# Band expansion issued from ScalarE's DMA queue in the first phase, on a two-layer metaformer kernel

## The chip, the cores and the metric

The kernel runs on one core of a Trainium2 chip. The metric is device time in microseconds (us) of one execution, the median of several runs.

## What is computed

The input is 32 frames of 56 x 56 positions with 96 channels, four videos of eight frames. Layer 0 is a focal modulation block: two spatial depthwise convolutions (3x3, 5x5) and two over time (3, 5 taps) with gelu, gates, and projections. Layer 1 is a 5x5 depthwise convolution with a gate. Each is followed by a quantised feed-forward network (fp8 products, fp16 sums).

```python
xs = x @ w_f + b_f
q, ctx, gates = (xs[..., :C], xs[..., C:2 * C], xs[..., 2 * C:])
for l, k in enumerate([k_sp0, k_sp1]):
    ctx = gelu(dwconv2d(ctx, k))
    ctx_all = ctx_all + ctx * gates[..., l:l + 1]
...
out = q * mod * mod_t
```

## The kernel before

There are four videos. For each video the kernel goes through a row phase (`rows1`), a channel phase (`phase_b`), a second row phase (`rows2`) and a second channel phase (`phase_g`). The first row phase of the first video, from about 31 to 272 us of the trace, is the stretch that the change touches. It treats 28 pairs of image rows, one pair in a turn. Every engine has its own program for a turn; the order in it is written out by hand in `turn_first`, and engines meet only through semaphores.

In one turn SyncE (SP) loads a row pair (`load_x`, L431, into `a_x`) and stores the projected `q` (`store_q`, L435, to `q_scratch`). VectorE takes statistics, GpSimd scales, TensorE (PE) transposes the pair in two halves (`tr_a`, L563), and multiplies: `q` (L569, two halves), `s_ctx` (L576, two halves) and `t_ctx` (L584, two parts). ScalarE (ACT) moves results out of PSUM: `xT_a` (L820, the transposed halves), `q_out` (L832, two halves) and `xB_a` (L825, a reordered copy of the transposed pair). From turn 3 on PE also runs dummy matmuls (`warm`, L643), twelve in turn 3 and two in each later turn.

The depthwise convolutions of the channel phases are matmuls with banded matrices. Their diagonals hold the taps. A short strip of taps for each channel is built in SBUF and stored to DRAM (`strip_t`, `strip_s`). From it, DRAM-to-DRAM transfers write every row of a band as the same strip at a shifted offset (`band_t`, `band_s`). This expansion is cut into 24 parts (`band_part`), and a part is four transfers: one of `band_t` (L399, 16 x 32 x 288 words) and three of `band_s` (L415, two of 16 x 392 words and one of 16 x 26 x 392 words). `q = part // 4` counts groups of 16 channels; the channel phase first waits for all of them (`s_band`).

In the program before SP issues part k + 2 in its turn k, behind `load_x` and `store_q`. So SP's one queue carries loads, stores and band parts:

```python
def turn_first(k, f, a):
    a(load_x, k + 1)
    a(store_q, k - 2)
    if 0 <= k + 2 < 24:
        band_part(k + 2)
```

`load_x` of a pair waits until the pair three places earlier is transposed (`a_tr`), and `store_q` until `q_out` of its pair is done. TensorE's `tr_a` of a pair's first half waits for the second `q_out` of the pair before, since both use PSUM bank `Z`:

```python
if h == 0:
    after(pe, nA.normed, n + 1)
    after(pe, a_q_out, 2 * n)
```

Of the kernel before, what the change touches and what calls it, by code (L numbers as in the profile page):

```python
# [32 lines left out]
W = 56  # L33
# [4 lines left out]
TP = 128  # L38
# [6 lines left out]
TROW = TPITCH + TP  # L45
TSTRIP = TP - 1 + TROW
DEEP = 4
KC = 3 * POS
STRIP = KC + POS - 1
EDGES = {0: 0, 1: 1, W - 2: 3, W - 1: 4}  # L50
INNER = 2
GROUP = 16
STRIPS = 5
# [4 lines left out]
def after(eng, sm, value):  # L58

    if value > 0:  # L60
        eng.wait_ge(sm, START + value)
# [18 lines left out]
def metaformer(nc, x, w_f, b_f, w_ft, b_ft, k_sp0, k_sp1, k_t0, k_t1, w_h, b_h, w_ht, b_ht,  # L80
# [3 lines left out]
    strip_t = nc.dram_tensor("strip_t", (C, TSTRIP), F32).ap()  # L84
    strip_s = nc.dram_tensor("strip_s", (C, 3, STRIPS, STRIP), F32).ap()
    band_t = nc.dram_tensor("band_t", (C, TP, TROW), F32).ap()
    band_s = [nc.dram_tensor(f"band_s{i}", (C, W, KC + W), F32).ap() for i in range(2)]
# [102 lines left out]
    with ExitStack() as ctx:  # L190
        def sem(name):
            return ctx.enter_context(nc.semaphore(name))
# [14 lines left out]
        s_band = [sem(f"bands_built{q}") for q in range(C // GROUP)]  # L207
        s_bias1 = sem("gate_bias1_set")
        s_id, s_cw, s_centred = sem("identities_made"), sem("w_centred_mm"), sem("w_centred")
        s_load, s_zero, s_tap, s_strip, s_band1 = (sem(n) for n in ("w_loaded", "strips_zeroed", "taps_placed", "strips_stored", "bands1_built"))  # L210
# [82 lines left out]
        def after_G(eng, v):  # L293
            wait_all(eng, (g_out, C * v + C))
# [34 lines left out]
        def turns1(v, lead, tail, turn):  # L329

            def f(op, r, *h):
                if v > 0 and 0 <= r < R:
                    op(1, R * (v - 1) + r, *h)

            def a(op, r, *h):
                if v < VIDEOS and 0 <= r < R:
                    op(R * v + r, *h)
            for k in range(-lead, R + tail):
                turn(k, f, a)
# [22 lines left out]
        def _(sp):  # L362
# [28 lines left out]
            sp.wait_ge(s_strip, 32)  # L391

            sp.wait_ge(s_const, N_CONST)
            def band_t_part(q, part):

                n = TP // 4
                src = bass.AP(tensor=strip_t.tensor, offset=GROUP * q * TSTRIP + TP - 1 - n * part,
                              ap=[[TSTRIP, GROUP], [-1, n], [1, TROW]])
                sp.dma_start(band_t[GROUP * q:GROUP * q + GROUP, n * part:n * part + n, :], src).then_inc(s_band[q], 16)  # L399

            def band_s_part(i, done, lo, n, r):

                for w, count, strip in [(w, 1, EDGES[w]) for w in EDGES] + [(2, W - 4, INNER)]:
                    src = bass.AP(tensor=strip_s.tensor, offset=((3 * lo + i) * STRIPS + strip) * STRIP + POS - 1 - W * r - w,
                                  ap=[[3 * STRIPS * STRIP, n], [-1, count], [1, KC]])
                    sp.dma_start(band_s[i][lo:lo + n, W * r + w:W * r + w + count, :], src).then_inc(done, 16)

            def band_half_part(i, q, side):

                lo, mid = GROUP * q, W // 2  # L410
                edges = [(w, 1, EDGES[w]) for w in EDGES if w // mid == side]
                for w, count, strip in edges + [(max(2, mid * side), mid - 2, INNER)]:
                    src = bass.AP(tensor=strip_s.tensor, offset=((3 * lo + i) * STRIPS + strip) * STRIP + W - 1 - w,
                                  ap=[[3 * STRIPS * STRIP, GROUP], [-1, count], [1, KC + W]])
                    sp.dma_start(band_s[i][lo:lo + GROUP, w:w + count, :], src).then_inc(s_band[q], 16)  # L415

            def band_part(part):

                q, i, side = part // 4, part // 2 % 2, part % 2
                band_t_part(q, part % 4)  # L420
                band_half_part(i, q, side)

            def load_s(dst, i, k, done):

# [24 lines left out]
            def rows1(v):  # L449
                if v > 0:  # L450
                    after_G(sp, v - 1)

                def turn(k, f, a):
                    a(load_x, k + 1)
                    f(store_out, k - 2)
                    a(store_q, k - 2)

                def turn_first(k, f, a):
                    a(load_x, k + 1)
                    a(store_q, k - 2)  # L460
                    if 0 <= k + 2 < 24:
                        band_part(k + 2)

                def turn_last(k, f, a):
                    f(store_out, k)
                turns1(v, 8, 8, turn_first if v == 0 else turn_last if v == VIDEOS else turn)
# [309 lines left out]
        def _(act):  # L776
# [5 lines left out]
                nc.scalar.activation(w2q[l][:], ps[:, 2 * l + 1, 0:HB * C].rearrange("p (m c) -> p m c", m=HB), ACT.Copy, saturate=False).then_inc(s_quant, 1)  # L782

            act.wait_ge(s_bias1, 1)

            def sd_f(l, n):
                norm_sd(act, nF[l], n, eps_t)
# [58 lines left out]
            def rows1(v):  # L846
                if v > 0:
                    after_G(act, v - 1)
                if v < VIDEOS:
                    after(act, a_ones, 2 * v + 2)  # L850

                def turn(k, f, a):
                    a(xT_a, k - 1, 1)
                    f(y16, k - 1, 1)
                    f(h8, k, 0)
                    a(q_out, k - 1, 0)
                    a(sd_a, k + 1)
                    f(xT_f, k + 1, 1)
                    f(h16, k + 1, 0)
                    a(q_out, k - 1, 1)  # L860
                    a(xB_a, k - 1)
                    f(xT_f, k + 2, 0)
                    f(sd_f, k + 4)
                    f(y16, k, 0)
                    a(xT_a, k, 0)
                    f(h16, k + 1, 1)

                def turn_first(k, f, a):
                    a(q_out, k - 1, 1)
                    a(xT_a, k, 0)  # L870
                    a(sd_a, k + 1)
                    a(xT_a, k, 1)
                    a(q_out, k, 0)
                    a(xB_a, k)

                def turn_last(k, f, a):
                    f(h8, k + 2, 0)
                    f(sd_f, k + 5)
                    f(h16, k + 3, 0)
                    f(xT_f, k + 4, 0)  # L880
                    f(y16, k + 1, 1)
                    f(xT_f, k + 4, 1)
                    f(h16, k + 3, 1)
                    f(y16, k + 2, 0)
                turns1(v, 8, 8, turn_first if v == 0 else turn_last if v == VIDEOS else turn)
# [461 lines left out]
```

## Time and profile before

| what | us |
| --- | --- |
| median of 3 runs | 4160.95 |
| lowest and highest run | 4159.97, 4163.74 |
| the profiled execution | 4160.61 |
| its span in the trace | 4159.0 |
| PE busy in the span | 3885.2 (93%) |
| ACT busy in the span | 3098.9 (75%) |

The span is the time from the first to the last instruction in the trace; 1.6 us of the execution lie around it. Times in rows are us from the start of the span. "SPq" is the issue of a DMA on SP's queue, from when the queue's engine takes it up until it is free for the next; the data moves outside of that row. The busy time of PE is modelled, so a PE that shows as busy all the time may still have small holes.

### The profile page before, as it was taken

The numbers are of one execution on the slowest core, as the hardware profiler recorded it, in microseconds if no ns is written. First come the engines' busy times: TensorE is split into PE (matmuls) and PEld (weight loads), VectorE is DVE, ScalarE is ACT, GpSimd is POOL, SyncE is SP. The second block draws the span as 40 slices with busy tenths as digits, with TensorE's granted clock in tenths as the row PEclk, the third lists the DMA queues.
The fourth block names the chain that finished last, engine by engine and source line by source line (L and its number), as shares of the span: only waits on it lengthen the run. The fifth ranks groups of instructions, "written<-read, shape, count | busy, mean of one in ns | idle before, by whom it ended". The sixth has DMA issues, their size and how long they took to land. (4 is left out here: it accounts for less than half of the span.)

```text
span 4159.0 us, 104845 instructions
## 1 busy us (share of the span) xinstructions
PE 3885.2 (93%) x28408; PEld 3389.7 (82%) x28408; DVE 3137.6 (75%) x8872; ACT 3098.9 (75%) x6238; POOL 2196.9 (53%) x2354
## 2 busy tenths in 40 slices
PE   5999999988999999989899999998899999998977
PEld 4779988877778998879678998887777899787955
DVE  2446658978995666997996665897899566699788
ACT  2457759965997776994898775996599777699477
POOL 1125545666654553666664554566655455366665
PEclk9999999988999999989999999998999999998955
DMA  6945538324445552215344554332444555331512
GB/s 187 264 126 140 140 104 215 80 76 108 120 115 135 139 139 76 78 51 130 100 121 124 139 140 105 80 78 74 109 118 117 134 139 139 77 77 51 133 44 57
DMA packets 591959, 475.98 MB, mean 114 GB/s; under 512 B 357450, under 2 KB 570059, under 8 KB 591563
## 3 DMA queue, kind: packets, MB, share of 16 engines
q1 hardware_dynamic: 591658, 472.16, 43.2%
q8 instruction: 166, 2.72, 0.3%
q14 instruction: 135, 1.10, 0.1%
HBM read 392.16 MB, written 125.27 MB: 124 GB/s over the span
## 5 line engine op out<-in xcount | busy, mean ns | idle before, releaser
L718 PE MATMUL ps<-b_sx,b_w 112*112 112x216 f32 (+1 forms) x4608 | 932.0, 352 | 40.0 <-DMA b_w<-band_s 30.2
L718 PEld LDWEIGHTS ps<-b_sx,b_w 112*112 112x112 f32 x4608 | 820.3, 179 | 79.7 <-issue 41.6
L322 POOL TENSOR_TENSOR f_x<-f_xn,st_rstd 112x768 fp8e5<-112x768 f32 x224 | 345.9, 1544 | 646.4 <-DVE st_rstd L314 326.3
L803 ACT ACTIVATE f_h<-ps 128x1344 f16<-128x1344 f32 x448 | 575.2, 1284 | 41.3 <-PE ps L544 35.6
L318 POOL TENSOR_TENSOR f_xn<-spat,stats 112x768 f32<-112x768 f32 x224 | 515.8, 2303 | 167.1 <-DVE stats L300 164.2
L1283 POOL TENSOR_TENSOR p2t<-g2t,second 128x196 f32<-128x196 f32 x384 | 230.5, 600 | 579.7 <-ACT g2t L942 579.1
L718 PE MATMUL ps<-g1s,b_w 112*112 112x216 f32 (+1 forms) x2304 | 488.9, 348 | 0.0
L1155 DVE TENSOR_REDUCE second<-ps 112x224 f32 (+1 forms) x384 | 150.4, 392 | 432.7 <-ACT ps L944 432.7
L808 ACT ACTIVATE f_h<-f_h 128x1344 fp8e5<-128x1344 f16 x336 | 444.6, 1323 | 0.0
L718 PEld LDWEIGHTS ps<-g1s,b_w 112*112 112x112 f32 x2304 | 401.8, 176 | 15.4
L544 PE MATMUL ps<-f_xT,w1q 96*128 96x448 fp8e5 x1344 | 372.6, 390 | 41.5 <-ACT f_h L803 40.8
L552 PE MATMUL ps<-w2q,f_h 128*112 128x96 fp8e5 x5376 | 393.4, 229 | 17.1 <-ACT f_h L808 11.1
L300 DVE BATCH_NORM_STATS2 stats<-spat 112x6 f32<-112x192 f32 x1344 | 386.4, 348 | 9.7 <-POOL f_x L322 7.8
L962 ACT ACTIVATE ps<-ps,cols 112x224 f32<-112x224 f32 x384 | 196.0, 510 | 261.8 <-PE ps L718 261.8
L1035 DVE TENSOR_SCALAR f_h<-f_h,b1q 128x448 f16<-128x448 f16 x1344 | 383.6, 339 | 9.0 <-ACT f_h L803 8.9
L552 PEld LDWEIGHTS ps<-w2q,f_h 128*112 128x112 fp8e5 x5376 | 366.1, 147 | 27.3 <-ACT f_h L808 20.5
L1311 POOL TENSOR_TENSOR b_sx<-second,d_mr 112x224 f32<-112x224 f32 x384 | 294.4, 768 | 142.4 <-DVE ps L1193 141.7
L944 ACT ACTIVATE ps<-ps 112x224 f32<-112x224 f32 x384 | 128.3, 334 | 283.3 <-PE ps L718 283.3
L537 PEld LDWEIGHTS ps<-ident,f_x 112*96 112x96 fp8e5 x1792 | 168.2, 136 | 176.5 <-issue 138.6
L1049 DVE TENSOR_TENSOR spat<-spat,f_y 112x384 f32<-112x384 f32 x448 | 291.7, 652 | 0.3
L322 POOL TENSOR_TENSOR a_x<-a_x,st_rstd 112x768 f32<-112x768 f32 x112 | 166.9, 1490 | 226.7 <-DVE st_rstd L314 226.7
L798 ACT ACTIVATE f_xT<-ps 96x448 fp8e5<-96x448 f32 x448 | 239.7, 535 | 44.3 <-PE ps L537 44.3
(110 smaller groups left out, 9317.7 us busy)
## 6 DMA issues: line engine op xcount, KB each, us to landing
b_w<-band_s SPq DMA_DIRECT2D x1536, 73.5 KB
b_w<-band_s SPq DMA_DIRECT2D x384, 147.0 KB, 2.2
b_wt<-band_t SPq DMA_DIRECT2D x384, 144.0 KB, 2.2
a_x<-in_x_dram SPq DMA_DIRECT2D x112, 336.0 KB, 3.4
q_scratch<-second SPq DMA_DIRECT2D x112, 336.0 KB, 3.6
second<-q_scratch SPq DMA_DIRECT2D x112, 336.0 KB, 3.2
c_x<-in_x_dram SPq DMA_DIRECT2D x224, 168.0 KB, 2.4
out_dram<-spat SPq DMA_DIRECT2D x112, 336.0 KB, 3.2
```

The source lines that it names most:

```text
L300: op = nc.vector.bn_stats(stats[:, s.slot + n % 2, i, :], src[:, 2 * i:2 * i + 2, :].rearrange("p t c -> p c t"))
L318: nc.gpsimd.tensor_tensor(dst, src, wide(moment(s.slot + n % 2, 1)), ALU.subtract).then_inc(s.centred, 1)
L322: nc.gpsimd.tensor_tensor(dst, src, wide(st_rstd[:, s.slot + n % 2, :]), ALU.mult, **cast).then_inc(s.normed, 1)
L544: mm = nc.tensor.matmul(ps[:, m, 0:HALF], w1q[l][:, 128 * m:128 * m + 128], f_xT[:, half(h)], start=True, stop=True)
L552: mm = nc.tensor.matmul(ps[0:POS, F_Y, C * j:C * j + C], f_h8[:, h, m, POS * j:POS * j + POS], w2q[l][:, m, :], start=(m == 0), stop=(m == ...
L718: mm = nc.tensor.matmul(o[:, :, lo:hi], w[:, POS * (1 - off):POS * (2 - off)], rhs(lo + off, hi + off), start=(i == 0), stop=(i == 2))
L798: nc.scalar.activation(f_xT[:, half(h)], ps[0:C, F_TR, 0:HALF], ACT.Copy, saturate=False).then_inc(sF[l].xT, 1)
L803: nc.scalar.activation(f_h16[:, h], ps[:, 0:HB, 0:HALF], ACT.Copy).then_inc(sF[l].h16, 1)
L808: nc.scalar.activation(f_h8[:, h], f_h16[:, h], ACT.Copy, saturate=False).then_inc(sF[l].h8[h], 1)
L1035: op = nc.vector.tensor_scalar(f_h16[:, h, m, :], f_h16[:, h, m, :], b1q[l][:, m:m + 1], 0.0, ALU.add, ALU.max)
L1049: nc.vector.tensor_tensor(x_half(n, h), x_half(n, h), f_y[:, h], ALU.add).then_inc(sF[l].out, 1)
L1311: nc.gpsimd.tensor_tensor(g_x[:, (j + 3) % DEEP], xn1[:, :, :, bass.ds(k + 3, 1)].rearrange("p t k o -> p t (k o)"), d_mr[:], ALU.subtract ...
```

## The change

SP no longer issues band parts in the first phase. ScalarE's program waits once for the stored strips, and its turn k of the first phase begins with part k + 3. The 96 transfers, their sizes and the semaphores that they raise are the same.

```diff
@@ sync
             def turn_first(k, f, a):
                 a(load_x, k + 1)
                 a(store_q, k - 2)
-                if 0 <= k + 2 < 24:
-                    band_part(k + 2)
@@ scalar
             act.wait_ge(s_bias1, 1)
+            act.wait_ge(s_strip, 32)
+
+            def band_t_part(q, part):
...
+                act.dma_start(band_t[GROUP * q:GROUP * q + GROUP, n * part:n * part + n, :], src).then_inc(s_band[q], 16)
+
+            def band_half_part(i, q, side):
...
+                    act.dma_start(band_s[i][lo:lo + GROUP, w:w + count, :], src).then_inc(s_band[q], 16)
...
                 def turn_first(k, f, a):
+                    if 0 <= k + 3 < 24:
+                        band_part(k + 3)
                     a(q_out, k - 1, 1)
                     a(xT_a, k, 0)
                     a(sd_a, k + 1)
```

Lines behind the removed part have other numbers in the changed kernel: `q_out` is L831 there, `xB_a` L824, `xT_a` L819, and the transfers of a part are L768 and L777.

On SP's engine, two turns in the steady part of the phase stood so before:

```order
L431 DMA a_x<-in_x_dram 112x8x96
L435 DMA q_scratch<-second 96x896
L399 DMA band_t<-strip_t 16x32x288
L415 DMA band_s<-strip_s 16x392 x2
L415 DMA band_s<-strip_s 16x26x392
L431 DMA a_x<-in_x_dram 112x8x96
L435 DMA q_scratch<-second 96x896
```

and now, with the start of the phase ahead of them:

```order
L390 DMA strip_s<-p_strip_s 96x6705
L409 DMA a_x<-in_x_dram 112x8x96 x4
L413 DMA q_scratch<-second 96x896
L409 DMA a_x<-in_x_dram 112x8x96
L413 DMA q_scratch<-second 96x896
```

The loads of the first pairs follow the strips directly, and no part stands between a store and the next load.

On ScalarE's engine, one steady turn before, with the semaphores that each row waits for (`a_q_mm` is raised by `q`, `a_t_mm` by `t_ctx`, `a_s_mm` by `s_ctx`, `a_transposed` by `tr_a`):

```order
L832 ACTIVATE second<-ps 96x448 [waits a_q_stored0,a_q_mm]
L825 ACTIVATE a_xB<-a_xT 96x8x7x16 [waits a_t_mm,a_xT_ready]
L832 ACTIVATE second<-ps 96x448 [waits a_q_mm]
L820 ACTIVATE a_xT<-ps 96x448 [waits a_s_mm,a_xB_ready,a_q_mm,a_transposed]
L309 ACTIVATE st_rstd<-stats,cols 112x8 [waits a_stats]
L820 ACTIVATE a_xT<-ps 96x448 [waits a_s_mm,a_xB_ready,a_q_mm,a_transposed]
```

and the same turn now:

```order
L831 ACTIVATE second<-ps 96x448 [waits a_q_stored0,a_q_mm]
L824 ACTIVATE a_xB<-a_xT 96x8x7x16 [waits a_t_mm,a_xT_ready]
L768 DMA band_t<-strip_t 16x32x288
L777 DMA band_s<-strip_s 16x392 x2
L777 DMA band_s<-strip_s 16x26x392
L831 ACTIVATE second<-ps 96x448 [waits a_q_mm]
L819 ACTIVATE a_xT<-ps 96x448 [waits a_s_mm,a_xB_ready,a_q_mm,a_transposed]
L309 ACTIVATE st_rstd<-stats,cols 112x8 [waits a_stats]
L819 ACTIVATE a_xT<-ps 96x448 [waits a_s_mm,a_xB_ready,a_q_mm,a_transposed]
```

The four issues of a part stand between `xB_a` and the second `q_out` of a pair.

At the start of the phase ScalarE's engine now has three whole parts ahead of its first square root, and a fourth ahead of the first `xT_a`; before there was none. The last of the three and the fourth read:

```order
L768 DMA band_t<-strip_t 16x32x288
L777 DMA band_s<-strip_s 16x392 x2
L777 DMA band_s<-strip_s 16x26x392
L309 ACT_TABLE_LOAD
L309 ACTIVATE st_rstd<-stats,cols 112x8 [waits a_stats]
L768 DMA band_t<-strip_t 16x32x288
L777 DMA band_s<-strip_s 16x392 x2
L777 DMA band_s<-strip_s 16x26x392
L819 ACTIVATE a_xT<-ps 96x448 [waits a_transposed]
```

The first pair's square root and transposed copy have thus moved behind twelve and sixteen DMA issues.

## Rows read from the trace of the kernel before

**Rows 1.** The page, its first line.

```profile
span 4159.0 us, 104845 instructions
```

**Rows 2.** Windows: stretch, length, busy of each engine, clock, DMA share, GB/s.

```profile
83.20:219.50 136.30, 136.30 (x830) 98.72 (x829) 60.10 (x162) 57.39 (x108) 26.45 (x18) 1.00 0.93 262
219.50:272.00 52.50, 52.50 (x331) 38.85 (x330) 21.91 (x56) 22.12 (x42) 8.82 (x6) 1.00 0.29 78
```

**Rows 3.** Timeline of one steady turn: start, length, engine, line, operation.

```profile
147.30 0.82 PE L584 MATMUL ps<-wft,a_xB 97*128 97x99 f32 x6
...
149.12 0.54 ACT L832 ACTIVATE second<-ps 96x448 f32<-96x448 f32 x1 [1.08 <-PE ps L569]
...
149.56 0.94 ACT L825 ACTIVATE a_xB<-a_xT 96x896 f32<-96x896 f32 x1
...
149.80 0.96 PE L569 MATMUL ps<-a_xT,wf 97*96 97x448 f32 x2
...
150.60 0.94 PE L576 MATMUL ps<-wf,a_xT 97*112 97x99 f32 x8
150.60 0.77 PEld L576 LDWEIGHTS ps<-wf,a_xT 97*112 97x112 f32 x7 [0.20 <-issue]
150.80 0.54 ACT L832 ACTIVATE second<-ps 96x448 f32<-96x448 f32 x1 [0.31 <-PE ps L569]
...
151.46 0.36 PEld L563 LDWEIGHTS ps<-ident,a_x 112*96 112x96 f32 x4
151.49 0.56 PE L563 MATMUL ps<-ident,a_x 112*96 112x112 f32 x4
```

**Rows 4.** Timeline of SP's queue over the same turn.

```profile
144.16 0.57 SPq L399 DMA_DIRECT2D band_t<-strip_t  x1
144.77 1.92 SPq L415 DMA_DIRECT2D band_s<-strip_s  x3
147.49 0.32 SPq L431 DMA_DIRECT2D a_x<-in_x_dram  x1
151.37 0.33 SPq L435 DMA_DIRECT2D q_scratch<-second  x1
```

**Rows 5.** Issues by line, first phase: length ns min/median/max; who waited for L431.

```profile
L399 SPq DMA_DIRECT2D band_t<-strip_t x24: 567/568/2060, 31.4 to 212.3; - x24
L415 SPq DMA_DIRECT2D band_s<-strip_s x72: 533/592/2346, 32.1 to 214.7; - x72
...
  DVE stats L300: 20.8, 3
```

**Rows 6.** Timeline of SP's queue: first, longest and last steady part.

```profile
83.57 0.57 SPq L399 DMA_DIRECT2D band_t<-strip_t  x1
...
175.07 3.54 SPq L415 DMA_DIRECT2D band_s<-strip_s  x3
...
212.32 0.57 SPq L399 DMA_DIRECT2D band_t<-strip_t  x1
```

**Rows 7.** Timeline of the start of the phase.

```profile
31.41 0.69 SPq L399 DMA_DIRECT2D band_t<-strip_t  x1
...
41.24 3.78 SPq L415 DMA_DIRECT2D band_s<-strip_s  x3
...
42.97 1.28 ACT L309 ACT_TABLE_LOAD   x1 [16.70 <-DVE stats L300]
...
47.56 0.54 ACT L820 ACTIVATE a_xT<-ps 96x448 f32<-96x448 f32 x1 [2.99 <-PE ps L563]
...
50.09 1.81 PE L569 MATMUL ps<-a_xT,wf 97*96 97x448 f32 x2 [0.95 <-ACT a_xT L820]
```

**Rows 8.** Window in that start.

```profile
40.00:44.00 4.00, 0.00 (x0) 0.00 (x0) 1.15 (x4) 1.03 (x1) 0.00 (x0) 1.00 1.04 299
```

**Rows 9.** Matmuls before the dummies; a window of the last phase.

```profile
66.50 0.95 PE L563 MATMUL ps<-ident,a_x 112*96 112x112 f32 x4
...
3992.00:4004.00 12.00, 10.79 (x76) 7.92 (x76) 10.69 (x30) 9.95 (x16) 7.35 (x4) 0.50 0.24 59
```

More of the change, by code:

```diff
@@ L393, in _ @@
             sp.wait_ge(s_const, N_CONST)
[L394 to L399, printed above, removed]
             def band_s_part(i, done, lo, n, r):
@@ L406, in band_s_part @@
                     sp.dma_start(band_s[i][lo:lo + n, W * r + w:W * r + w + count, :], src).then_inc(done, 16)
[L408 to L421, printed above, removed]
             def load_s(dst, i, k, done):
@@ L784, in _, with band_part @@
             act.wait_ge(s_bias1, 1)
+            act.wait_ge(s_strip, 32)
+            def band_t_part(q, part):
+                n = TP // 4
+                src = bass.AP(tensor=strip_t.tensor, offset=GROUP * q * TSTRIP + TP - 1 - n * part,
+                              ap=[[TSTRIP, GROUP], [-1, n], [1, TROW]])
+                act.dma_start(band_t[GROUP * q:GROUP * q + GROUP, n * part:n * part + n, :], src).then_inc(s_band[q], 16)
+            def band_half_part(i, q, side):
+                lo, mid = GROUP * q, W // 2
+                edges = [(w, 1, EDGES[w]) for w in EDGES if w // mid == side]
+                for w, count, strip in edges + [(max(2, mid * side), mid - 2, INNER)]:
+                    src = bass.AP(tensor=strip_s.tensor, offset=((3 * lo + i) * STRIPS + strip) * STRIP + W - 1 - w,
+                                  ap=[[3 * STRIPS * STRIP, GROUP], [-1, count], [1, KC + W]])
+                    act.dma_start(band_s[i][lo:lo + GROUP, w:w + count, :], src).then_inc(s_band[q], 16)
+            def band_part(part):
+                q, i, side = part // 4, part // 2 % 2, part % 2
+                band_t_part(q, part % 4)
+                band_half_part(i, q, side)
             def sd_f(l, n):
```

## The prediction, made before the changed kernel ran

> **What bounds the kernel now.** I first took the windows over the first phase, since only there does the change touch anything; the rest of the span of 4159.0 us [rows 1] keeps its program. In the stretch in which parts are issued PE is busy for all of 136.30 us, at granted clock 1.00, while the 16 DMA engines are busy for 0.93 of it; in the next stretch, which has the same turns without parts, PE is again busy throughout and the DMA share is 0.29 [rows 2]. Then the timeline of one turn. The first `t_ctx` row ends at 148.12, `q` at 150.76, `s_ctx` at 151.54, and the load of weights for the next pair's transposes starts at 151.46 [rows 3]. PE goes from one block to the next with no hole. ScalarE waits for it, not the reverse: its second `q_out` starts 0.04 us after PE's `q` ends.
>
> There is one place where PE is only just not waiting. `tr_a` needs the second `q_out` (150.80 + 0.54 = 151.34), and its weights start 0.12 us later, which is 0.09 us after the previous ones could end (150.60 + 0.77 for the loads of `s_ctx`). So whatever delays this `q_out` delays PE by the same amount, in every turn, and all that follows on PE in order (dummies, `t_ctx`, `q`) slides with it. Between the first issue of the first steady part and that of the last lie 128.75 us and 17 turns, 7.57 us each [rows 6]; there are 18 such parts.
>
> **What it removes.** SP loses 24 parts. A part costs its queue 0.57 + 1.92 and a gap, 144.16 to 146.69, so 2.53 us [rows 4]. The load behind it starts at 147.49, 0.8 us after the part is issued, because it waits for `tr_a`; the store starts at 151.37, 0.03 us after `q_out`. SP was therefore late for neither. Only at the start did somebody wait for a load: VectorE, three times, 20.8 us in all [rows 5]. In the steady turns the gain is nothing. What hides the loads is the three buffers of `a_x`.
>
> The Trainium skill, in "DMA: Bandwidth & Descriptors", section "Issuing engines are not separate DMA queues", says the same of bandwidth: transfers issued by different engines share the 16 DMA engines, and only the sequencer's issue time is saved. By that rule alone the change would gain at most issue time. The trace agrees that this issue time is not waited for.
>
> **What it adds in a steady turn.** ScalarE has to issue the four transfers between `xB_a` and the second `q_out`. No row shows a DMA issued by ScalarE, so I bound it from SP's rows: 2.53 us without back-pressure, and the start by three cases.
>
> - Early: the issues wait for nothing but what stands ahead of them in the program, and `xB_a` is handed on while the engine still works. Its last unmet wait is for `t_ctx`, done at 148.12 [rows 3]. That engine does take instructions ahead: `xB_a` starts at 149.56, 0.10 us before `q_out` ends at 149.66. I allow 0.15 us to get from that wait to the first issue, 148.27, and end at 150.80. The second `q_out` has to be handed over after that, some 0.1 us, so it starts at about 150.95 in place of 150.80. That is 0.15 us per turn.
> - Middle: the issues begin when `xB_a` starts, 149.56. They end at 152.09, 1.4 us late.
> - Late: they begin when `xB_a` ends, 150.50. They end at 153.03, 2.3 us late.
>
> I take the early case. The sum: 18 x 0.15 = 2.7 us.
>
> The Trainium skill has a rule that bears on this choice: "Perfetto Trace Analysis", section "DVE / Act Engine Instruction", says that an activation is pushed into a wait queue and the sequencer is then free for the next instruction. With it the early case holds; without it the late one could. No row here shows it for a DMA.
>
> **Back-pressure.** A part's issue is not always 2.53 us. Of the 18 steady parts, twelve are within 0.1 us of it; the others are longer, the longest 4.15 us (0.57 and then 3.54 from 175.07 [rows 6]). Summed over all 18 from the rows of the queue, the excess is 5.2 us. On SP it fell into spare time; on ScalarE it falls straight on `q_out`. The DMA share stays about the same (0.93), so I expect excess of the same kind; longer turns and loads on another queue ease it, and I take 0.7 of it, 3.6 us. Bounds: 0 and, with DMA engines as full as at the start, twice the amount, 10 us.
>
> **The start.** Before, parts and loads took turns on SP, and issue ran at the rate at which data drained. Parts 0 to 2 and two loads were issued from 31.41 to 45.02, at 299 GB/s in the window shown [rows 7, 8]. ScalarE meanwhile was free: its table load came at 42.97, when the statistics were ready, and the first `xT_a` at 47.56. Now the loads land some microseconds earlier, but ScalarE must first have issued parts 0 to 2 before the square root and part 3 before `xT_a`. A part moves 1.26 MB, a load 0.34 MB. By 45.02 4.45 MB were issued, and at 0.28 MB per us 3.6 MB had drained, so about 0.9 to 1.0 MB can stand in the queue. For part 3 to be issued, 5.0 MB of parts and 1.0 MB of three loads less 1.0 MB must have drained: 5.0 / 0.28 = 18 us from 31.9, so 49.9. The other chain, from the end of part 2's issue (3.8 / 0.28 = 13.6, so 45.5) through table load to `xT_a` as before (4.59 us), gives 50.1. Against 47.56 this is 2.5 us late. One hole of PE before 50.09 closes in part and I leave it out. Behind it PE is continuous at its slow level, so the 2.4 to 2.5 us stay. Bounds: if the queue held everything, four parts would be issued in 10.1 us, by 41.5, the first `xT_a` would come at about 44.2, and the start would gain 3.4 us; if ScalarE's share of the DMA engines is only half while loads run, it loses 5.
>
> **Sum.** 2.7 + 3.6 + 2.5 = 8.8 us, rounded to 9. The profiled execution took 4160.6, its span and 1.6 us around it; the median of the runs, 4160.95, is 0.3 above it. Forecast: 4161 + 9 = 4170. It is 0.22%, and 0.2% (8.3 us) is about what a measurement of this kernel can tell from no change, so the sign of the verdict is nearly even within this forecast.
>
> **The rivals.**
>
> - *ScalarE issues in step with its work* (middle or late case). 18 x 1.4 = 25 us or 18 x 2.3 = 41 us, with start and back-pressure 31 to 47 us: 4192 to 4208. For it: no row shows a DMA issue overtaking an activation. Against it: the 0.10 us overlap above. Chance 0.2.
> - *The loads were the limit and the start gains.* VectorE's 20.8 us of waiting is real and ends in a late first transpose. If ScalarE's queue takes four parts without back-pressure, the start gains 3.4 us; if in addition PE, fed without holes, reaches its fast level before the dummies, a turn of transition is shortened. Before the dummies four transposes take 0.95 us, later 0.56 [rows 3, 9]; by that ratio a turn at the slow level takes up to 12.8 us, not 7.57, so a turn saved from it gives up to 5 us more. That gives 4161 + 2.7 - 3.4, so 4160, and down to 4152. It decides from the point where ScalarE's sixteen issues are done before 44 us. Against it: SP's own issues of 3.78 us for what takes 1.92 [rows 4, 7] show a queue that is full. Chance 0.17, of which 0.07 is below -8.3 us.
> - *The clock falls.* With holes of 0.15 us I see no cause, but the last phase shows PE at 0.50 with 10.79 of 12 us busy [rows 9], so a less than full PE can sit at the low of its two levels, 1.2 GHz. If the holes of 1.4 to 2.3 us come, this could follow; doubling a turn costs up to 7.6 us, and 18 turns 136 us. Chance 0.03.
> - *It does nothing:* ScalarE's issues end before 150.76 and back-pressure disappears. Then only the start remains, 4161 to 4164. It is the lower edge of the forecast; its chance is in the 0.6.
>
> **How the numbers follow.** Forecast 0.6, own range 4162 to 4179 (0 + 0 + 1 below, 5 + 10 + 3 above): half of it lies above 4169.3. Rivals 0.2, 0.17, 0.03. Slower by over 0.2%: 0.3 + 0.2 + 0.03 = 0.53. Faster: 0.07. Within: 0.40. The range: below 4158 stands 0.1, above 4195 the late half of the first rival and the clock, 0.1 or a bit more. Range 4158 to 4195.
>
> **What would show each step.** Right: ScalarE's part starts near `t_ctx`'s end, some 1.3 us before `xB_a`; the second `q_out` starts within 0.3 us of `q`'s end when the part was unhindered, and later by the excess when not; turns last 7.7 to 8.0 us on average; ScalarE's first `xT_a` is at 49 to 51. Wrong: turns of 9 us or more, with issues only after `xB_a` (the rival), or a first `xT_a` before 46. What would upset the whole is a cost of ScalarE's issue unlike SP's: 0.5 us more per part is 9 us more.

## The result, and the profile after

| what | before | after |
| --- | --- | --- |
| median of 5 runs, us | 4159.97 | 4183.12 |
| lowest and highest run | 4150.66, 4163.74 | 4165.18, 4190.22 |
| ratio of the times, 95% interval | | 1.0051 [1.0026, 1.0076] |
| span of the profiled execution | 4159.0 | 4181.3 |

The changed kernel is slower by half a per cent, 23 us between the medians. The forecast was 4170; the time lies in the range of 4158 to 4195, but the step from before is 23 us where 9 was forecast.

The page after, with its first line (against [rows 1]) and the two queues that carry data, q1 of SP and q10 of ScalarE (packets, MB, share of the 16 engines' time):

```profile
span 4181.3 us, 104845 instructions
...
q1 hardware_dynamic: 567082, 441.14, 39.7%
q10 hardware_dynamic: 24576, 31.02, 2.7%
```

The instructions are as many as before, and 31 MB have moved to a queue of their own. Where the time went shows in the end of the first row phase. The channel phase begins on GpSimd with a MEMSET that waits for the last store of that phase. The timeline of GpSimd before:

```profile
273.73 0.77 POOL L1274 MEMSET second<- 96x800 f32 x1 [13.10 <-DMA q_scratch<-second]
```

and after:

```profile
291.68 0.77 POOL L1275 MEMSET second<- 96x800 f32 x1 [13.10 <-DMA q_scratch<-second]
```

That is 17.95 us of the 22.3 us by which the span grew. Behind this point the program is the same, and its length (span less this moment) is 3885.3 us before and 3889.6 after. In the profiled executions of the eleven kernels below it was anything from 3873.7 to 3896.6, so a difference of 4 us there can't be put down to the change from one trace. The first phase is therefore judged here by its end in the trace, the whole by the ratio.

The windows of the stretch with steady parts and of the stretch behind it (stretch, length, busy of PE, PEld, DVE, ACT, POOL, clock, DMA share, GB/s), against [rows 2]:

```profile
83.20:237.00 153.80, 137.14 (x829) 98.65 (x828) 60.14 (x162) 57.45 (x109) 26.43 (x18) 1.00 0.82 232
237.00:290.00 53.00, 53.00 (x336) 39.35 (x334) 21.95 (x56) 22.58 (x42) 8.81 (x6) 1.00 0.27 75
```

PE does the same work, 137 us in place of 136, in 153.8 us in place of 136.3. So there are now 16.7 us in which PE has nothing to do, only where parts are issued, and its clock has stayed at full speed. The waits of that phase (us in total, times, longest) name the cause; the row of PE did not exist before:

```profile
PE ps L539 <- ACT second L831: 16.7, 18, 0.9
...
DVE stats L300 <- DMA a_x<-in_x_dram: 9.4, 2, 7.8
```

PE's `tr_a` waits for `q_out` 18 times, 0.93 us each: once in each steady turn. VectorE's waits for a load, 20.8 us in [rows 5], have shrunk to 9.4: the first statistics start at 34.77 in place of 41.72. The start of the phase gains nothing by it, since ScalarE is issuing until 42.97:

```profile
37.96 5.01 ACTq L777 DMA_DIRECT2D band_s<-strip_s  x3
...
43.01 1.28 ACT L309 ACT_TABLE_LOAD   x1 [16.91 <-issue]
...
48.30 0.54 ACT L819 ACTIVATE a_xT<-ps 96x448 f32<-96x448 f32 x1 [3.69 <-PE ps L539]
```

"ACTq" is the issue of a DMA by ScalarE, as "SPq" is by SP. The table load belongs to the first square root, which stands behind three parts; it comes at nearly the same moment as before, 42.97 then.

The timeline of one steady turn, against [rows 3, 4]:

```profile
149.72 0.54 ACT L831 ACTIVATE second<-ps 96x448 f32<-96x448 f32 x1 [1.08 <-PE ps L545]
149.80 0.57 ACTq L768 DMA_DIRECT2D band_t<-strip_t  x1
150.16 0.94 ACT L824 ACTIVATE a_xB<-a_xT 96x896 f32<-96x896 f32 x1
...
150.40 1.93 ACTq L777 DMA_DIRECT2D band_s<-strip_s  x3
150.40 0.96 PE L545 MATMUL ps<-a_xT,wf 97*96 97x448 f32 x2
...
151.20 0.94 PE L552 MATMUL ps<-wf,a_xT 97*112 97x99 f32 x8
...
152.38 0.54 ACT L831 ACTIVATE second<-ps 96x448 f32<-96x448 f32 x1 [1.28 <-PE ps L545]
152.94 0.32 SPq L413 DMA_DIRECT2D q_scratch<-second  x1
...
153.06 0.56 PE L539 MATMUL ps<-ident,a_x 112*96 112x112 f32 x4 [0.92 <-ACT second L831]
```

Read it from the first row. The first `q_out` starts at 149.72, the part's first issue 0.08 us later, and `xB_a`, which stands ahead of the part in the program, only at 150.16. Four issues take until 152.33. The second `q_out` starts 0.05 us after that, at 152.38, though the `q` it reads was done at 151.36. PE has finished `s_ctx` at 152.14 and waits until 153.06. The turn takes 8.55 us in place of 7.57: the first row phase is longer by 18 x 0.98 = 17.6 us, and the remaining 0.3 us come from its start.

### The profile page after: what moved, and what is told of

It is laid out like the page before. It is cut to its first block and busy times, and to the rows that moved or that the text cites. A ratio compares the mean times of both kernels' runs of the same rounds, so it can differ in the third digit from the quotient of the medians.

```text
span 4181.3 us, 104845 instructions
## 1 busy us (share of the span) xinstructions
PE 3895.5 (93%) x28408; PEld 3399.2 (81%) x28408; DVE 3129.4 (75%) x8872; ACT 3098.0 (74%) x6238; POOL 2195.9 (53%) x2354
## 3 DMA queue, kind: packets, MB, share of 16 engines
q10 hardware_dynamic: 24576, 31.02, 2.7%
## 5 line engine op out<-in xcount | busy, mean ns | idle before, releaser
L1050 DVE TENSOR_TENSOR spat<-spat,f_y 112x384 f32<-112x384 f32 x448 | 279.2, 624 | 0.3
```

The lines of the kernel that those rows point to most:

```text
L1050: nc.vector.tensor_tensor(x_half(n, h), x_half(n, h), f_y[:, h], ALU.add).then_inc(sF[l].out, 1)
```

## The experiments

Each kernel ran in turns with the kernel before on the same chip, so each ratio has its own base. "End" is the end of the first row phase in the trace, 273.7 before and 291.7 after; "turn" is the length of a steady turn there.

| kernel | median us | ratio, 95% interval | end | turn |
| --- | --- | --- | --- | --- |
| e1_after_sd | 4166.11 | 1.0001 [0.9987, 1.0015] | 275.6 | 7.57, some to 8.3 |
| e2_three_issues | 4173.97 | 1.0020 [1.0005, 1.0035] | 281.4 | 7.83, one of 8.1 |
| e3_six_issues | 4238.13 | 1.0170 [1.0145, 1.0195] | 344.8 | 9.83 to 12.7 |
| e4_one_issue | 4169.85 | 1.0010 [0.9997, 1.0024] | 280.6 | 7.57 |
| e5_after_q_out | 4167.69 | 1.0008 [0.9994, 1.0021] | 279.1 | 7.57, half 7.7 to 8.5 |
| e6_late_parts | 4159.41 | 0.9989 [0.9976, 1.0002] | 269.1 | 7.57, three to 7.9 |
| e7_changed_again | 4188.24 | 1.0067 [1.0053, 1.0080] | 291.1 | 8.55 |
| e8_dummies_first | 4168.31 | 1.0014 [0.9997, 1.0030] | 271.8 | 7.48 |
| e9_late_and_dummies | 4212.83 | 1.0148 [1.0133, 1.0162] | 340.2 | 8.94 to 12.6 |
| e10_before_dummies | 4147.53 | 0.9996 [0.9983, 1.0009] | 272.9 | 7.48 |
| e11_slot_late_dummies | 4153.79 | 0.9977 [0.9966, 0.9988] | 266.2 | 7.48 |

The kernel before had medians of 4164.5 us beside the first four kernels that follow, 4163.77 beside the next four, 4150.75 beside the two after them and 4164.21 beside the last.

**e1_after_sd: another slot.** The part is issued later in ScalarE's turn, where the turn has spare time.

```diff
                 def turn_first(k, f, a):
-                    if 0 <= k + 3 < 24:
-                        band_part(k + 3)
                     a(q_out, k - 1, 1)
                     a(xT_a, k, 0)
                     a(sd_a, k + 1)
+                    if 0 <= k + 3 < 24:
+                        band_part(k + 3)
                     a(xT_a, k, 1)
```

> The whole part stays on ScalarE's queue but stands two places later in the turn, between sd_a and the second xT_a. Theory 1 (a DMA issue starts about 0.08 us after the last activation ahead of it has its semaphore met, and holds back only what stands behind it): the issues start 0.1 us after the first xT_a starts, take 2.5 us, and end about 0.4 us before the second xT_a is wanted, so nothing on TensorE waits; steady turns last 7.57 us, the first row phase is about 17 us shorter than in the changed kernel, 4161 to 4166 us in all. Theory 2 (a part costs ScalarE's queue about 1 us a turn wherever it stands, through the queue or through shared descriptor generation): turns stay at 8.5 us, time as the changed kernel.

Measured: no difference to the kernel before, phase end 275.6. ScalarE's timeline:

```profile
152.91 0.54 ACT L819 ACTIVATE a_xT<-ps 96x448 f32<-96x448 f32 x1 [0.74 <-PE ps L539]
152.92 0.57 ACTq L768 DMA_DIRECT2D band_t<-strip_t  x1
153.35 0.29 ACT L309 ACTIVATE st_rstd<-stats,cols 112x8 f32<-112x8 f32 x1
153.53 2.03 ACTq L777 DMA_DIRECT2D band_s<-strip_s  x3
155.90 0.54 ACT L819 ACTIVATE a_xT<-ps 96x448 f32<-96x448 f32 x1 [2.25 <-PE ps L539]
```

The issue starts 0.01 us after the first `xT_a` starts, and ahead of the square root (153.35) behind which it stands in the program. The next activation waits for PE, as it did anyway. So a part costs nothing where ScalarE's next activation is not yet due. Here back-pressure (issues that take longer than 1.93 us for the three `band_s`) did come back: with turns of 7.57 the starts of `t_ctx` show four longer ones (7.75, 8.30, 8.19, 8.03), 2.0 us in all, which is the whole of the phase's 1.9 us.

**e2_three_issues, e4_one_issue, e3_six_issues: the size of the part.** With ScalarE issuing only the three `band_s`, only the one `band_t`, or six transfers (`band_t` cut into three, the same bytes), in the slot of the change. What ScalarE does not issue, SP does, as before.

```diff
# e2: SP issues band_t, ScalarE the three band_s
@@ sync
                     a(store_q, k - 2)
+                    if 0 <= k + 2 < 24:
+                        band_t_part((k + 2) // 4, (k + 2) % 4)
@@ scalar
                 q, i, side = part // 4, part // 2 % 2, part % 2
-                band_t_part(q, part % 4)
                 band_half_part(i, q, side)
# e4: SP issues the three band_s, ScalarE band_t
@@ sync
                     a(store_q, k - 2)
+                    if 0 <= k + 2 < 24:
+                        band_half_part((k + 2) // 2 % 2, (k + 2) // 4, (k + 2) % 2)
@@ scalar
                 band_t_part(q, part % 4)
-                band_half_part(i, q, side)
# e3: three issues for band_t
-                n = TP // 4
...
+                for lo, n in ((0, 11), (11, 11), (22, 10)):
```

> The changed place, but band_t's transfer is back on SP; ScalarE issues the three of band_s. Theory 1 (threshold: delay = end of the issues less the moment at which q is done): three issues end 1.93 us after their start, 0.4 us late, so turns of 7.95 us and 18 x 0.6 = 10 us less than the changed kernel in the first row phase. Theory 2 (proportional to the number of issues): three quarters of 0.98, turns of 8.3 us, 4.4 us less than the changed kernel.

> The changed place, but only band_t's transfer on ScalarE; SP issues the three of band_s. Theory 1: the issue ends 1.0 us before q is done, no delay, turns of 7.57 us, first row phase as before. Proportional theory: 0.25 us a turn, turns of 7.8 us, 4.4 us more than before.

> The changed place, with band_t's transfer of a part cut into three of 11, 11 and 10 rows: six issues, the same bytes. Theory 1: two more issues of 0.6 us lie wholly past the moment at which q is done, so turns of 8.55 + 1.2 = 9.75 us and 18 x 1.2 = 22 us more than the changed kernel. Proportional theory: 0.98 x 6 / 4, turns of 9.05 us, 9 us more. If the delay came from bytes and DMA engines, nothing changes. If holes of over 2 us a turn let TensorE's clock fall, turns of 12 us or more.

Measured with one issue: all turns 7.57. With three: 7.83, 0.26 longer. With four (the change): 0.98 longer. With six: 2.26 longer where the clock held. The lengthening is what lies beyond a fixed allowance: four issues last 2.53 us and three 1.82 (146.75 to 148.57 below), so 1.55 and 1.56 us of them are free. That is the time from the first issue, 149.80, to the end of `q`, 151.36, in the turn above. So the delay is what stands beyond `q`'s end, not a share of the issues. ScalarE's rows in e2 show the same start as in the change, 0.08 us after the first `q_out`:

```profile
146.67 0.54 ACT L839 ACTIVATE second<-ps 96x448 f32<-96x448 f32 x1 [1.08 <-PE ps L554]
146.75 0.53 ACTq L786 DMA_DIRECT2D band_s<-strip_s  x1
147.11 0.94 ACT L832 ACTIVATE a_xB<-a_xT 96x896 f32<-96x896 f32 x1
147.32 1.25 ACTq L786 DMA_DIRECT2D band_s<-strip_s  x2
...
148.62 0.54 ACT L839 ACTIVATE second<-ps 96x448 f32<-96x448 f32 x1 [0.57 <-PE ps L554]
```

Both kernels that split a part over two queues lose at the start a part of what they save in the turns, against the changed kernel (e2 saves 18 x 0.72 = 13.0 us, e4 17.6). The second `xT_a` behind the twelve dummies, which came at 79.33 before and 79.66 after, came at 82.16 in e2 and at 86.23 in e4. In e4 that 6.90 us is all by which the phase grew (280.62 - 273.73 = 6.89). Its start shows who was held: SP's queue had issues of over 6 us ahead of the loads.

```profile
31.62 2.18 ACTq L779 DMA_DIRECT2D band_t<-strip_t  x3
...
34.14 6.22 SPq L408 DMA_DIRECT2D band_s<-strip_s  x3
...
42.23 6.74 SPq L408 DMA_DIRECT2D band_s<-strip_s  x3
...
53.30 0.54 ACT L829 ACTIVATE a_xT<-ps 96x448 f32<-96x448 f32 x1 [2.99 <-PE ps L550]
```

e3 brought something else. Its phase grew by 71.1 us. The start is 4.2 of it (first `t_ctx` behind the twelve dummies at 82.10, before 77.88). PE's waits for the late `q_out` are 44.5 us, 18 waits of 2.2 to 3.6 us: most are 2.2, and most of the longer ones follow issues that back-pressure had stretched. The last 22 us are the clock: for the same work PE was busy for 158.7 us in these 18 turns, where 136.3 were needed before. PE's hole in a turn of 9.83 us:

```profile
159.80 0.56 PE L539 MATMUL ps<-ident,a_x 112*96 112x112 f32 x4 [2.20 <-ACT second L832]
```

and two windows (stretch, length, busy of PE, PEld, DVE, ACT, POOL, clock, DMA share, GB/s):

```profile
165.00:185.00 20.00, 15.20 (x94) 10.92 (x93) 6.63 (x18) 6.38 (x12) 2.94 (x2) 1.00 0.73 198
185.00:205.00 20.00, 14.89 (x71) 10.41 (x70) 4.73 (x13) 5.84 (x11) 1.48 (x2) 0.77 0.61 164
```

In the second window PE is as busy as in the first with 71 matmul records in place of 94: it did a quarter less at nearly the same busy time, and the granted clock fell with it.

**e5_after_q_out: must the last activation have been executed, or only released?** The part stands directly behind the second `q_out`.

```diff
                 def turn_first(k, f, a):
+                    a(q_out, k - 1, 1)
                     if 0 <= k + 3 < 24:
                         band_part(k + 3)
-                    a(q_out, k - 1, 1)
                     a(xT_a, k, 0)
```

> The part stands one place later than in the changed kernel: behind the second q_out and ahead of the first xT_a. Theory 1 (a DMA issue waits until the activations ahead of it have their semaphores met, its direct predecessor included): the issues start 0.1 us after the second q_out starts, near the end of q, run 2.5 us, and hold the first xT_a back by about 1.3 us; TensorE's next transpose has 1.9 us to spare there, so turns of 7.57 us. Variant (the direct predecessor may still be waiting): the issues start with xB_a, over 1 us before the second q_out. Theory 2 (a cost wherever it stands) is already hard to hold, and would give 8.5 us.

Measured: phase end 279.1, ScalarE's timeline:

```profile
153.48 0.54 ACT L831 ACTIVATE second<-ps 96x448 f32<-96x448 f32 x1 [0.31 <-PE ps L545]
153.49 0.57 ACTq L768 DMA_DIRECT2D band_t<-strip_t  x1
154.09 2.84 ACTq L777 DMA_DIRECT2D band_s<-strip_s  x3
```

The issue starts 0.01 us after the activation directly ahead of it starts, not at its end (0.54 us later), and not before it has what it waits for. The variant in which the activation directly ahead may still be waiting is ruled out by this. The slot has little spare time: the three `band_s` took 2.1 us in most turns here, and where they took more, as the 2.84 in this turn, the next `xT_a` was late, and nine turns of 7.75 to 8.46 add 4.65 us. The start adds 0.8.

**e6_late_parts: nothing at the start.** The slot of e1, and turn k issues part k, not k + 3.

```diff
                     a(sd_a, k + 1)
+                    if 0 <= k < 24:
+                        band_part(k)
                     a(xT_a, k, 1)
```

> Parts between sd_a and the second xT_a, and three turns later: part k in turn k, so that no part stands ahead of the first loads and activations. If the start is held by the band parts in the DMA engines and in ScalarE's queue, the first xT_a comes at about 40 us in place of 47 to 48, the first row phase ends about 7 us before that of the kernel before, near 267, and the time is 4154 us against 4161, if the later parts cost nothing. If the start is bound by something else (the strips, PE's slow level until the dummies), the phase ends within 1 us of before, 273 to 276.

Measured: phase end 269.1, 4.6 us ahead of the kernel before, not the 7 expected, and ratio 0.9989 with an interval that just takes in 1. ScalarE's first rows, against [rows 7]:

```profile
37.88 0.30 ACT L309 ACTIVATE st_rstd<-stats,cols 112x8 f32<-112x8 f32 x1
...
41.17 0.54 ACT L819 ACTIVATE a_xT<-ps 96x448 f32<-96x448 f32 x1 [2.99 <-PE ps L539]
41.18 0.71 ACTq L768 DMA_DIRECT2D band_t<-strip_t  x1
...
43.88 0.54 ACT L819 ACTIVATE a_xT<-ps 96x448 f32<-96x448 f32 x1 [1.98 <-issue]
```

The first `xT_a` comes 6.4 us earlier than before; the first part still holds the second one for 1.98 us. At `t_ctx` behind the twelve dummies 5.3 us of the gain are left (72.63, before 77.88), and three longer turns take 0.6 of them.

**e7_changed_again.** The changed kernel once more, beside e5, e6 and e8.

> The changed kernel a second time, for its time on the chip on which the others of this call run and for the lengths of the stages it does not touch. The first row phase should end at 291.7 us within 0.5; the stages behind it should sum to that of before within the few us by which they differ between executions, so the ratio to before lies near 1 + 18/4161 = 1.0043.

Measured: 1.0067 [1.0053, 1.0080], above the 1.0043 expected; turns of 8.55 again, phase end 291.1, 17.4 us after the kernel before. Its first `xT_a` came at 47.39 and its `t_ctx` behind the twelve dummies at 77.59, 0.3 us ahead of before, where the first execution was 0.3 behind. So the start differs from before by no more than it scatters, and the phase's loss is that of the turns. But even the lower end of the interval is 22 us, so some 5 us arise outside the first phase; where is open.

**e8_dummies_first: cover for the late `q_out`.** The changed kernel, with PE's dummy matmuls ahead of the transposes that need the late `q_out`, not behind them.

```diff
                 def turn_first(k, f, a):
-                    if 3 <= k < R:
-                        warm(12 if k == 3 else 2)
                     a(t_ctx, k - 2, 0)
...
                     a(s_ctx, k - 1, 1)
+                    if 3 <= k + 1 < R:
+                        warm(12 if k + 1 == 3 else 2)
                     a(tr_a, k, 0)
```

> The changed kernel with the dummy matmuls of a turn ahead of the first transpose (tr_a) that waits for the second q_out, not behind it; the same number of each. If the delay acts through TensorE's wait at that transpose alone, the dummies' 1.7 us cover the 1.0 us: turns of 7.6 to 7.9 us, because the transposes then wait a little for the first xT_a, and the first row phase ends 12 to 17 us before the changed kernel's. If the delay also acts through another chain (loads, statistics, stores), turns stay near 8.5 us.

Measured: 7.48 us in all turns, with parts and without, less than the 7.6 to 7.9 expected, phase end 271.8. The second `q_out` is as late as in the change, but PE is at its dummies (1.91 us) when it comes:

```profile
141.24 0.57 ACTq L768 DMA_DIRECT2D band_t<-strip_t  x1
...
143.41 1.91 PE L619 MATMUL ps<-ident,tmean 128*128 128x512 f32 x4
...
143.82 0.54 ACT L831 ACTIVATE second<-ps 96x448 f32<-96x448 f32 x1 [1.28 <-PE ps L545]
...
145.16 0.55 PE L539 MATMUL ps<-ident,a_x 112*96 112x112 f32 x4
```

So the whole loss of the turns hangs on that one wait. The time of the whole, 1.0014, is higher than the phase (1.9 us shorter than before) would give. In this profiled execution the stages behind took 3896.6 us, the most of all; why is open.

**e9_late_and_dummies: both gains together.** e6 and e8 in one kernel: the part behind `sd_a`, part k in turn k, dummies first.

> ScalarE issues part k in its turn k, behind sd_a (the kernel with late parts), and the dummy matmuls stand ahead of tr_a(k, 0) in the PE turn. My theory: the two gains are independent. The late parts gave the start back (first row phase 269.1 in place of 273.7), and the dummies in the place of the wait for q_out took a turn from 7.57 to 7.48. So 20 turns by 0.09 = 1.8 us less than with late parts alone, and turns that were lengthened by back-pressure (7.6 to 7.9) fall to 7.48 as well, since a q_out that is up to about a microsecond late is covered: the row phase ends at 266.5 to 267.5, the time is 4155 to 4158. Rival: the late q_out or xT_a, not the weights of tr_a, limits this turn; then it stays at 7.57 and the phase ends at 269, the time is 4159.

Measured: 1.0148, phase end 340.2. Both my theory and its rival failed. ScalarE's and PE's rows of one turn:

```profile
146.34 0.54 ACT L819 ACTIVATE a_xT<-ps 96x448 f32<-96x448 f32 x1 [2.36 <-PE ps L539]
146.34 0.57 ACTq L768 DMA_DIRECT2D band_t<-strip_t  x1
...
146.95 2.07 ACTq L777 DMA_DIRECT2D band_s<-strip_s  x3
...
149.19 0.54 ACT L819 ACTIVATE a_xT<-ps 96x448 f32<-96x448 f32 x1 [2.13 <-issue]
...
149.79 1.29 PE L545 MATMUL ps<-a_xT,wf 97*96 97x448 f32 x2 [1.56 <-ACT a_xT L819]
```

The spare time of e1's slot was the dummies themselves: they stood between the transposes of the two halves and so between the two `xT_a`. With the dummies moved away, the two are due 1.3 us apart, the part's issue takes 2.7, and the second `xT_a` is late: PE waits for it 22 times, 32.2 us in all. Then the clock falls as in e3. Two turns that follow each other:

```profile
158.37:167.31 8.94, 7.50 (x48) 5.41 (x47) 3.26 (x9) 3.20 (x6) 1.47 (x1) 1.00 0.73 219
167.31:179.39 12.08, 10.66 (x49) 7.44 (x47) 3.26 (x9) 3.19 (x6) 1.47 (x1) 0.72 0.59 167
```

Against e10 the phase lost 67.3 us though its `t_ctx` behind the twelve dummies came 7.4 us earlier, 74.7 us in 22 turns. The holes are 32 of them (8.94 - 7.48 = 1.46 us a turn), so the fallen clock cost the other 42.

**e10_before_dummies: the fair base.** The kernel before with the same edit of PE as e8.

> The kernel before (parts on SP) with the dummies ahead of tr_a(k, 0), nothing else. My theory: the turn of the kernel before contains about 0.1 us of PE waiting for q_out; the dummies cover it, so all turns behind the twelve dummies take 7.48 in place of 7.57: 22 turns by 0.09, 2.0 us, row phase end at 271.8, time about 4158, not told from the kernel before. This kernel is then the fair base for the changed kernel with dummies first, whose phase also ended at 271.8: the change itself would cost nothing beyond the start there. Rival: the 7.48 came from ScalarE being late in its turn, not from the place of the dummies; then the turn here is 7.57 and the phase ends at 273.7.

Measured: turns of 7.48 as in my theory, so 0.09 us of each old turn were PE's wait for `q_out`. The phase end is 272.9, not 271.8, since its start is slower by 1.45 us (`t_ctx` behind the twelve dummies at 79.33, before 77.88). The window of [rows 2] reads

```profile
83.20:219.50 136.30, 136.30 (x839) 98.68 (x840) 59.29 (x164) 58.54 (x110) 26.44 (x18) 1.00 0.93 262
```

The time is not told from the kernel before. Against this base e8 ends its phase 1.08 us earlier, and its `t_ctx` came 1.08 us earlier too: with the wait covered, the change costs nothing in the turns, which are 7.48 in both traces.

**e11_slot_late_dummies: the gains where they don't meet.** The slot of the change, dummies first (so the late `q_out` is covered), and part k - 1 in turn k (so the start is free).

```diff
                 def turn_first(k, f, a):
-                    if 0 <= k + 3 < 24:
-                        band_part(k + 3)
+                    if 0 <= k - 1 < 24:
+                        band_part(k - 1)
                     a(q_out, k - 1, 1)
```

> The changed kernel's slot (parts between xB_a and the second q_out), but ScalarE issues part k - 1 in its turn k, so that the first pair goes through without parts; and the dummy matmuls stand ahead of tr_a(k, 0). The kernel with late parts and dummies lost 1.73 us in each turn, since the dummies no longer stood between the two xT_a that enclosed its parts. My theory: dummies cover only the slot that they stand behind. Here the late one is q_out, whose reader tr_a comes behind 1.9 us of dummies, so each steady turn takes 7.48 and PE waits nowhere, at granted clock 1.00. The start loses no time to parts: first xT_a at about 41.2 and first q at 43 to 44, so the turn that follows the twelve dummies has its t_ctx at 71 to 72.5 in place of 78.25. With 193.5 us from there to the end of the row phase, as with dummies first, it ends at 265 to 266.5, some 8 us ahead of the kernel before (273.7): the ratio is 0.998, which the measurement can just tell from no change. Rival: dummies first is what exposes xT_a whatever the slot; then turns are over 8.5 us, the clock falls in a part of them, and the time is over 4190.

Measured: 0.9977 [0.9966, 0.9988], the one kernel here that is faster than the kernel before beyond its interval. The start, and the window of [rows 2]:

```profile
41.45 0.54 ACT L819 ACTIVATE a_xT<-ps 96x448 f32<-96x448 f32 x1 [2.99 <-PE ps L539]
...
43.07 0.54 ACT L819 ACTIVATE a_xT<-ps 96x448 f32<-96x448 f32 x1 [0.88 <-PE ps L539]
```

```profile
83.20:219.50 136.30, 136.30 (x841) 98.62 (x840) 59.23 (x163) 58.85 (x110) 26.47 (x18) 1.00 0.94 266
```

PE is busy throughout at clock 1.00 and does 841 matmul records, e10 839, the kernel before 830. `t_ctx` behind the twelve dummies starts at 72.64, 6.69 us ahead of e10, and the phase ends 6.69 us ahead of it: against e10 all of the gain is the start. Against the kernel before the phase ends 7.6 us earlier: 5.2 are the start and 2.3 the turns of 7.48, which e10 has too.

## Why the prediction was right or wrong

**What bounds the kernel: right.** PE's work bounded the turns, and the second `q_out` was the one thing that it only just didn't wait for. This is the wait that appeared, 18 times, and e10 puts 0.09 us a turn on it even before the change. That SP's share of the work was hidden held too: turns are 7.48 us with parts on SP (e10) and on ScalarE (e8).

**The steady turn: the failed step.** The prediction took the early case, issues from 148.27 to 150.80, 0.15 us per turn and 2.7 in all; it measured 0.98 and 17.6. The duration was right (0.57 + 1.93 and gaps, 2.53 us). The start was not: of the three cases none was the chip's. In the turn of [rows 3] the issues would have begun at 149.20, 0.08 us after the first `q_out` starts, between early (148.27) and middle (149.56), so `q_out` came at 151.8 and not at 150.95. The step argued that the last unmet wait ahead was that of `xB_a` for `t_ctx`, at 148.12. But the first `q_out` stands ahead of `xB_a` and is released only with its `q`, at 149.12, and the issue behind both had to wait for the later of the two. I had listed that row and didn't count its wait. With it the early case gives 149.12 + 0.08 + 2.53 + 0.05 = 151.78 and 0.98 us. So the mechanism of the early case was the right one (the issue doesn't wait for execution), read from the wrong row. The time fell into the range all the same, by the range's width: its upper part was there for back-pressure and for later issues, not for this.

The Trainium skill, "Perfetto Trace Analysis", section "DVE / Act Engine Instruction", says that an activation goes into a wait queue and leaves the sequencer free. The traces agree in so far as an issue starts while activations ahead of it are yet to be executed (`xB_a` 0.36 us later, the square root in e1 0.43 us later). They add a limit: in all three slots (the change, e1, e5) the issue started only when the last activation ahead that waits was released: 0.08, 0.01 and 0.01 us after that activation's start.

**Back-pressure: 3.6 predicted, none measured.** All 18 steady turns are 8.55 to 8.57 us, and every three `band_s` took 1.93 or 1.94 us. The prediction had said that longer turns ease it, and the DMA share did fall from 0.93 to 0.82. But longer turns are not what kept it away. In e8 and e11 the parts stand in the same slot, with turns of 7.48 and DMA shares of 0.91 and 0.94 in the window of [rows 2], and of all their steady parts only one each is longer, 2.23 and 2.12 us. In e3 turns of 9.83 and more had it, with six issues. In other slots it came with turns of 7.57: 2.0 us in e1, 4.65 us in e5, on either side of the 3.6. With four issues it thus went with the slot; what in the slot does it is not shown. (The prediction counted twelve of SP's 18 steady parts within 0.1 us of 2.53; they are ten. Its sum of 5.2 us is right.)

**The start: 2.5 predicted, 0.3 and -0.3 measured (e7).** The first `xT_a` came at 48.30, against 50.1 predicted and 47.56 before. The mechanism was right, since ScalarE's last issue of part 3 ended at 48.25, 0.05 us ahead of it, as in e7 (47.34 and 47.39). The size was not: ScalarE's three parts were issued by 42.97, where 45.5 was worked out, and part 3 by 48.25, not 49.9. The term that was off is what can be issued and not yet moved, 0.9 to 1.0 MB in the sum. By 43.0 three loads and three parts were issued, 4.9 MB (a part is 31.02 / 24 = 1.29 MB, not 1.26), and at 288 GB/s since 31.4 3.3 MB had moved: some 1.6 MB stood. Whether two queues hold more than one was not tried. And nearly half of what `xT_a` lost closed before `q`, 50.50 against 50.09. e6 shows the price of having parts there at all: without them the first `xT_a` comes at 41.2, 6.4 us ahead of before and 7.1 ahead of the changed kernel. Both lose this to parts ahead of the first pair, one through SP, the other through ScalarE.

**The sum** was 2.7 + 3.6 + 2.5 = 8.8; measured in the trace 17.6 + 0 + 0.3 = 17.9. The medians differ by 23 us, and by 24 in e7, whose phase grew by 17.4. These 5 and 7 us lie behind the first phase, in stages that the change doesn't touch, and stay open.

**The rivals.** *Issues in step with the work* (4192 to 4208) was wrong in its mechanism, since the issue didn't wait for `xB_a`; the time, and the 0.98 us a turn, lie between it and the forecast. *The start gains* was wrong as the change stands (ScalarE's sixteen issues ended at 48.25, and it asked for 44). e6 and e11 do gain at the start, with a first `xT_a` 3 us ahead of its 44.2, but by another way: they have no parts there. Its lower end, 4152, left out the 2.7 us of the turns; with them its own terms give 4155. *The clock falls* didn't happen with holes of 0.92 us. It did in e3 (2.2 us and more) and e9 (1.4 us and more), at some 1.2 us and 1.9 us per turn on average, with holes of the length that this rival named. *It does nothing* was wrong, though back-pressure did disappear.

## What to carry to other kernels

A DMA issued by an engine that also computes is not free for that engine. On ScalarE here it started when the last instruction ahead of it had what it waits for, and held everything behind it for its whole issue time (about 0.6 us each). Count from the latest wait of all instructions ahead, not from that of the last one, and put the issue where the engine's next instruction is not yet due. Spare time in a slot belongs to whatever fills it on the other engine: before two gains are put together, ask whether both live on the same filler. Work that is not needed until much later does not belong ahead of the first tile.

## What the runs showed of the hardware

- A DMA issue on ScalarE's queue took as long as on SP's: 0.57 us for `band_t`, 1.93 for three `band_s`, and up to 5.01 us for three at the start, with both queues at work (DMA share 0.99, 288 GB/s from 31.4 to 43.0). SP alone had 3.78 us for three in [rows 7].
- PE's clock fell in e9 although PE waited for 1.9 us at most at a time. With 0.92 us idle in each turn of 8.55 us the granted clock was 1.00 throughout. With 1.4 us idle in turns of 8.94 (e9) it was 0.72 over mostly every second turn, and 0.53, close to the lower level of 1.2 GHz, in the part of such a turn from 172 to 178 us; with 2.2 us and more idle in turns of 9.8 and more (e3) it was 1.00 over one stretch of 20 us and 0.77 over the next. A slow turn of e9 takes 12.1 us. Holes can thus cost more than they last: 42 us of clock beside 32 us of holes in e9.
- In e9 the turns mostly came in pairs, one of 8.9 us and one of 12.1. What decides in which turn the clock falls was not tried.
